# First group's query stack made by TensorE from early tiles, and its first maxima placed among the last expert, the turns and the query projections

### What does this kernel compute?

```python
x = x + xattn0(layernorm(x), ctx)        # linear cross-attention over 4096 context tokens
x = x + relative_attention(layernorm(x))
x = x + moe(layernorm(x))                # u + 2 shared experts + top 2 of 8 routed experts
x = x + cross_attention(layernorm(x), ctx, mask)   # <- the change is at the start of this one
x = x + attention_with_rope_and_mlp(x)
x = x + attention_and_moe(x)

def cross_attention(q, kv, key_padding_mask):      # q 4 x 256 x 256, kv 4 x 4096 x 256, 16 heads of 16
    Q = q @ Wq + bq                                # split into heads
    K, V = split(kv @ Wkv + bkv)
    attn = softmax(where(mask, -inf, Q @ K.T * scale))
    return (attn @ V) @ Wo + bo
```

### Which lines change?

The stack of group 0's queries is no longer laid by DMAs from the projections of all tokens. The first two tiles (batch 0) are normalised as soon as they are complete, turned, and multiplied by a weight whose columns already stand in the stacked order (`wq1`, prepared by VectorE during the mixture of experts); ScalarE and VectorE make high and low parts and the mask row in place. The last expert's second layer is opened up tile by tile, in PSUM banks 2 and 3 instead of the pair banks: three tiles, the early turn, a fourth tile, the product for the stack, and then four tiles with a unit of group 0's first pass behind each. Further units stand between the turns of the remaining queries and between their 4 projections: 13 maxima in all are issued before the plain run of them on VectorE. The keys of group 0 are loaded once the routed experts' last block is out, no longer after the last residual tile; the placement of the key tiles in memory is changed for that. The projections for all tokens stay, for the other groups.

```diff
@@ -146,6 +146,18 @@
         r_w = wb[:, 0:3072].rearrange("p (w k n) -> p w k n", w=6, k=KT)
         l_w = wb[:, 0:2048].rearrange("p (w k n) -> p w k n", w=4, k=KT)
 
+        q1_stack = wb[:, 3072:3328].bitcast(F16).rearrange("p (r n) -> p r n", r=2)
+        wq1 = wb[:, 3328:3840].rearrange("p (k r n) -> p k r n", k=KT, r=2)
+        q1_cols = wb[:, 3840:3852]
+        q1_loaded = wb[:, 3852:3856].rearrange("p (r c) -> p r c", c=2)
+        q1_bias = q1_loaded[:, :, 0]
+        q1_high_bias, q1_low_bias = (q1_cols[:, 2 * i:2 * i + 2] for i in range(2))
+        q1_low_scale, q1_sign, q1_mask_row, q1_stacked = (q1_cols[:, i:i + 1] for i in range(6, 10))
+        tok_flat = tok[:, :, :].rearrange("p t d -> p (t d)")
+        q1_xT = tok_flat[:, 0:512].rearrange("p (k n) -> p k n", k=KT)
+        q1_low = tok_flat[:, 512:1024].rearrange("p (r n) -> p r n", r=2)
+        q1_high = tok_flat[:, 1024:1280].bitcast(F16).rearrange("p (r n) -> p r n", r=2)
+
 
         s_tokens = sem("tokens_loaded")
         s_start = sem("constants_loaded")
...
@@ -425,7 +437,8 @@
             junk3 = sb("junk3", [P, D], F32, sc)
 
             w_f = [sb(f"w_f{i}", [P, WPIECES, 512], F32, sc) for i in range(2)]
-            w_part = [[sb(f"w_{part}{i}", [P, WPIECES, 512], F16, sc) for i in range(2)] for part in ("hi", "lo")]
+            w_slot = [[sb(f"w_{part}{i}", [P, WPIECES, 512], F16, sc) for part in ("hi", "lo")] for i in range(2)]
+            w_part = [[w_slot[i][c] for i in range(2)] for c in range(2)]
             b_1 = [sb(f"b_1{i}", [P, HM], F32, sc) for i in range(4)]
 
             x_part = [sb(f"x_s_{part}", [P, KT, NTOK], F16, sc) for part in ("hi", "lo")]
...
@@ -516,10 +529,13 @@
         with ExitStack() as sc:
             q_hi = sb("q_hi", [P, KT, NTOK], F16, sc)
             q_lo = sb("q_lo", [P, KT, NTOK], F16, sc)
-            kst = [sb(f"kst{i}", [P, 2, S2], F16, sc) for i in range(NBK)]
-            qs = [sb(f"qs{i}", [P, 2, S], F16, sc) for i in range(NBK)]
+            kst_1 = sb("kst1", [P, 2, S2], F16, sc)
+            qs = [q1_stack] + [sb(f"qs{i}", [P, 2, S], F16, sc)[:, :, :] for i in range(1, NBK)]
+            sb("beside_first_keys", [P, 320], F32, sc)
+            kst = [sb("kst0", [P, 2, S2], F16, sc), kst_1] + [sb(f"kst{i}", [P, 2, S2], F16, sc) for i in range(2, NBK)]
             vst = [sb(f"vst{i}", [P, CH, GH * HV], F32, sc) for i in range(2)]
-        norm3 = Norm()
+        norm3a, norm3b = Norm(tiles=2), Norm(tiles=T - 2)
+        first_turn = Turn(u, [(q1_xT, None, None)], jobs=1)
         turn3 = Turn(u, [(xT, None, None)])
         s_qx = sem("cross_q_product")
         s_qxh = sem("cross_q_high")
...
@@ -717,14 +733,11 @@
             eng.wait_ge(s_mst, 16 * (H // GH))
 
 
-        def first_queries(eng, e):
-            for r, src in enumerate((q_hi, q_lo, q_hi)):
-                for p in range(2):
-                    at, frm = HALF * e + HD * r, 2 * HD * p + HD * e
-                    eng.dma_start(qs[0][at:at + HD, p, :], src[frm:frm + HD, 0, 0:S]).then_inc(s_q[0], 16)
-
         def query_rows(g):
-            return 32 + 96 * (g // NBK + 1) + (96 if g % NBK == 0 else 0)
+            return 32 + 96 * (g // NBK + (0 if g % NBK == 0 else 1))
+
+        HIDDEN_DONE, BLOCKS_OUT = hidden_before(JOBS), out_before(JOBS - 1)
+        LAST_OUT = [bank[2][:, 0:D], bank[3][:, 0:D]]
 
         @block.sync
         def _(sp):
...
@@ -761,6 +774,11 @@
                     sp.dma_start(wkv[:, :, :], a["wkv"].rearrange("(k p) n -> p k n", p=P)).then_inc(s_wkv, 16)
                     sp.dma_start(wqo_x[:, 0], a["wq_x"].rearrange("(k p) n -> p k n", p=P)).then_inc(s_wkv, 16)
                     sp.dma_start(wqo_x[:, 1], a["wo_x"].rearrange("(k p) n -> p k n", p=P)).then_inc(s_wkv, 16)
+                    at = COL_AT["L1_xattn_bq"][0]
+                    for h in range(GH):
+                        src = a["cols"][h * HD:(h + 1) * HD, at:at + 2].rearrange("(o f) c -> o f c", o=1)
+                        sp.dma_start(q1_loaded[HALF * (h % 2):HALF * (h % 2 + 1), h // 2, :],
+                                     src.to_broadcast([4, HD, 2])).then_inc(s_wkv, 16)
 
             sp.wait_ge(s_pool, 2)
             sp.dma_start(ones_scr.rearrange("o (p n) -> (o p) n", p=P), ones[:, :]).then_inc(s_xz, 16)
...
@@ -888,16 +906,15 @@
                     sp.dma_start(kst[i][at:at + 3, :, :],
                                  ones_scr.rearrange("o (p n) -> o p n", p=2).to_broadcast([3, 2, S2])).then_inc(s_q[i], 16)
 
-            sp.wait_ge(s_x, 3 * T)
+            sp.wait_ge(s_w2, BLOCKS_OUT)
             sp.wait_ge(s_xz, 32)
             load_keys(0, 0)
             load_keys(0, 1)
             one_rows(0)
-            sp.wait_ge(s_init4, NBK)
-            sp.wait_ge(s_qxl, 1)
-            first_queries(sp, 0)
+            sp.wait_ge(s_x, 3 * T)
+            sp.wait_ge(s_init4, NBK - 1)
             for k in range(KT):
-                sp.wait_ge(s_qxl, 2 * (k + 1))
+                sp.wait_ge(s_qxl, 2 + 2 * (k + 1))
                 for part, src in enumerate((q_hi, q_lo)):
                     for g in range(2):
                         sp.dma_start(q_scr[:, 2 * k + g, part].rearrange("b f q -> f b q"),
...
@@ -1232,31 +1249,30 @@
             def out_bank_free(n):
 
                 last = n - 4
-                blocks = out_before(1), out_before(JOBS - 1)
-                if last >= blocks[1]:
-                    pe.wait_ge(s_acc, last + 1 - (blocks[1] - blocks[0]))
-                elif last >= blocks[0]:
-                    pe.wait_ge(s_yb, last + 1 - blocks[0])
+                if last >= out_before(1):
+                    pe.wait_ge(s_yb, last + 1 - out_before(1))
                 elif last >= 0:
                     pe.wait_ge(s_acc, last + 1)
 
             def second_layer(q):
-                w_hi, w_lo = w_part[0][q % 2], w_part[1][q % 2]
                 low_parts_done(pe, (q, 1))
                 if q == 0:
                     pe.wait_ge(s_logs, 1)
                 for t in range(out_tiles(q)):
-                    n = out_before(q) + t
-                    pe.wait_ge(s_hlo, hidden_before(q) + (t // 4 + 1) * HM)
-                    out_bank_free(n)
-                    at = t * P if shared(q) else (q % 2) * BLK + t * P
-                    for m in range(HM):
-                        wc = slice(m % 2 * D, (m % 2 + 1) * D)
-                        for h_, w in ((0, w_hi), (0, w_lo), (1, w_hi)):
-                            last = pe.matmul(out_bank(n), hid_part[h_][:, m, at:at + P],
-                                             w[:, WPIECES // 2 + m // 2, wc], start=(m == 0 and h_ == 0 and w is w_hi),
-                                             stop=(m == HM - 1 and h_ == 1))
-                    last.then_inc(s_w2, 1)
+                    out_bank_free(out_before(q) + t)
+                    out_tile(q, t, out_bank(out_before(q) + t))
+
+            def out_tile(q, t, to):
+                w_hi, w_lo = w_part[0][q % 2], w_part[1][q % 2]
+                pe.wait_ge(s_hlo, hidden_before(q) + (t // 4 + 1) * HM)
+                at = t * P if shared(q) else (q % 2) * BLK + t * P
+                for m in range(HM):
+                    wc = slice(m % 2 * D, (m % 2 + 1) * D)
+                    for h_, w in ((0, w_hi), (0, w_lo), (1, w_hi)):
+                        last = pe.matmul(to, hid_part[h_][:, m, at:at + P],
+                                         w[:, WPIECES // 2 + m // 2, wc], start=(m == 0 and h_ == 0 and w is w_hi),
+                                         stop=(m == HM - 1 and h_ == 1))
+                last.then_inc(s_w2, 1)
 
             def ranks():
 
...
@@ -1310,21 +1326,7 @@
                     second_layer(q - 1)
             second_layer(NBLK)
             first_layer(JOBS - 1)
-            second_layer(JOBS - 1)
-
-
-            pe_turn(pe, turn3, tiles_ready(norm3))
-            turned(pe, turn3)
-            for m in range(KT):
-                for half in range(2):
-                    job = 2 * m + half
-                    if job >= 2:
-                        pe.wait_ge(s_qxl, job - 1)
-                    for k in range(KT):
-                        last = pe.matmul(bank[2 + job % 2], wqo_x[:, 0, k, m * P:(m + 1) * P],
-                                         xT[:, k, half * 512:(half + 1) * 512], start=(k == 0), stop=(k == KT - 1))
-                    last.then_inc(s_qx, 1)
-            pe.wait_ge(s_qxl, 4)
+            low_parts_done(pe, (JOBS - 1, 1))
 
 
             ring = Ring()
...
@@ -1332,6 +1334,9 @@
             def first_pass(g, i):
 
                 p, qt, kb = product_of(i)
+                if i == 0 and g == 0:
+                    pe.wait_ge(s_qxl, 2)
+                    pe.wait_ge(s_yb, BLK // P * NBLK)
                 if i == 0:
                     pe.wait_ge(s_q[g % NBK], query_rows(g))
                 if i % (PAIRS // 2) == 0:
...
@@ -1373,10 +1378,80 @@
```

(186 more changed lines are left out.)

### Where does the old version spend its time?

The page is one execution under the profiler, slowest core; times in us unless marked ns, Lnnn a source line. Parts: engine busy times, 40 slices in busy tenths (PEclk is TensorE's granted clock), DMA queues, the critical chain, the costliest instruction groups (busy, mean ns, idle before and its releaser), DMA issues.

```text
span 1905.7 us, 35069 instructions
## 1 busy us (share of the span) xinstructions
PE 1652.7 (87%) x14028; PEld 899.7 (47%) x14028; DVE 1345.5 (71%) x2072; ACT 1094.5 (57%) x1962; POOL 276.3 (14%) x248
## 2 busy tenths in 40 slices
PE   6988868999798999866999999999999678786877
PEld 4666655666567888521333333333333332462352
DVE  5333344380466898659999999999992588747768
ACT  4312112888644887312999999999999306421620
POOL 3323002898330000300000000000000000000000
PEclk9999979999898999965999999999999788897978
DMA  8224011999633765257334533543310081018000
GB/s 328 74 82 128 1 45 35 294 295 296 208 106 124 246 222 199 68 83 135 65 61 79 101 62 62 90 91 61 64 46 2 8 111 48 1 44 119 21 1 23
DMA packets 144751, 196.64 MB, mean 103 GB/s; under 512 B 34550, under 2 KB 109960, under 8 KB 140328
## 3 DMA queue, kind: packets, MB, share of 16 engines
q1 hardware_dynamic: 142668, 190.02, 38.6%
q0 software_dynamic: 1728, 4.33, 0.7%
q10 hardware_dynamic: 192, 0.05, 0.0%
HBM read 142.94 MB, written 51.00 MB: 102 GB/s over the span
## 4 chain that ended last, share of the span: by engine, by line
PE 43%; DVE 42%; issue 4%; POOL 4%; DMA 3%; ACT 3%; SPq 1%; another core or an unknown queue 1%; ACTq 0%; DVEq 0%; POOLq 0%
DVE mx_part L2247 28%; PE bank L1214 5%; PE pair L1256 5%; DVE mx L2366 3%; PE bank L1067 2%; PE pair L1182 2%; PE pair L1169 2%; PE bank L1358 2%; PE pair L1417 2%; POOL k_part L2604 2%; PE bank L1111 2%; PE bank L252 2%; PE pair L1576 2%; PE bank L310 2%; POOL c_lo L2591 1%
## 5 line engine op out<-in xcount | busy, mean ns | idle before, releaser
L1776 ACT ACTIVATE pexp_all<-bank 128x512 f32<-128x512 f32 x1024 | 551.9, 595 | 85.6 <-PE bank L1372 72.2
L2247 DVE TENSOR_REDUCE mx_part<-pair 128x2 f32<-128x1024 f32 x512 | 582.9, 1213 | 4.4 <-PE pair L1344 2.2
L1358 PE MATMUL bank<-pexp_all,vst 128*17 128x256 f32 x4096 | 321.3, 386 | 5.9 <-issue 5.9
L1344 PE MATMUL pair<-kst,qs 49*128 49x512 f16 x1024 | 209.8, 406 | 32.8 <-DVE mx_part L2247 28.4
L1372 PE MATMUL bank<-qs,kst 52*128 52x256 f16 x2048 | 203.0, 271 | 0.0
L1344 PEld LDWEIGHTS pair<-kst,qs 49*128 49x128 f16 x1024 | 50.3, 93 | 262.1 <-DVE mx_part L2247 215.8
L1372 PEld LDWEIGHTS bank<-qs,kst 52*128 52x128 f16 x2048 | 120.6, 95 | 56.8 <-ACT pexp_all L1776 18.4
L1794 ACT ACTIVATE pexp_all<-bank 128x512 f32<-128x512 f32 x128 | 67.6, 595 | 115.3 <-PE bank L1480 115.0
L1358 PEld LDWEIGHTS bank<-pexp_all,vst 128*17 128x17 f32 x4096 | 68.6, 95 | 114.4 <-issue 104.8
L1707 ACT ACTIVATE hid_f<-bank,b 128x256 f32<-128x256 f32 (+1 forms) x152 | 78.6, 519 | 49.8 <-PE bank L1214 34.1
L1256 PE MATMUL pair<-w_hi,hid_hi 128*128 128x256 f16 x368 | 101.1, 275 | 2.5 <-DVE w_lo L2069 1.4
(11 more groups left out here) (339 smaller groups left out, 3097.9 us busy)
## 6 DMA issues: line engine op xcount, KB each, us to landing
w_f<-in_w_all SPq DMA_DIRECT2D x34, 1024.0 KB, 5.7
kst<-k_scr SPq DMA_DIRECT2D x192, 128.0 KB
v_scr<-v_st SPq DMA_DIRECT2D x64, 272.0 KB, 3.2
vst<-v_scr SPq DMA_DIRECT2D x16, 1088.0 KB, 5.8
ctx_sb<-in_ctx SPq DMA_DIRECT2D x16, 1024.0 KB, 5.0
cT<-in_ctxT SPq DMA_DIRECT2D x32, 512.0 KB, 5.4
k_scr<-k_part SPq DMA_DIRECT2D x128, 128.0 KB, 3.5
x_slots<-zeros SPq DMA_DIRECT2D x1, 3840.0 KB, 21.1
```

The costliest lines, as they stand in the source:

```text
L1344: last = pe.matmul(pair[n % 2][:, e * 512:(e + 1) * 512], qs[g % NBK][rws, p, qt * P:(qt + 1) * P], kst[g % NBK][rws, p, kb * 512:(kb + 1) ...
L1358: last = pe.matmul(bank[3][32 * h:32 * h + HV, 0:S], vst[g % 2][:, c, h * HV:(h + 1) * HV], unit_exp[n % NUE][:, p * S:(p + 1) * S], start ...
L1776: act.activation(unit_exp[n % NUE], bank[SCORE_BANKS[n % 3]], ACT.Exp, scale=SCALE).then_inc(s_exp, 1)
L2247: dve.tensor_reduce(mx_part[:, :, 2 * p + qt, kb], pair[n % 2][:, :].rearrange("p (e k) -> p e k", e=2), X_AXIS, ALU.max).then_inc(s_mx, 1)
```

### How fast was the old version?

| | before |
|---|---|
| time, median of 3 | 1895.56 us |
| span of the profiled execution | 1905.7 us |
| TensorE (PE) busy | 1652.7 us, 87% |
| VectorE (DVE) busy | 1345.5 us, 71% |
| ScalarE (ACT) busy | 1094.5 us, 57% |
| GpSimd (POOL) busy | 276.3 us, 14% |
| `group_max` (L2247), 512 reductions | 582.9 us busy, 4.4 us idle just before them |
| exponentials of the second pass (L1776), 1024 | 551.9 us busy, 85.6 us idle before them |
| chain that ended last | PE 43%, DVE 42% |

### Faster or slower?

Run time went up by 0.55%.

The changed kernel takes 1905.46 us (median of 5 runs, 1899.02 to 1914.99) against 1895.56 us (5 runs, 1888.50 to 1896.73): 1.0055 times, with a 95% interval of 1.0036 to 1.0075. It is slower by 0.36 to 0.75%, about 10 us.

A forecast was written before the change was run, and what follows sets the result against it. TensorE, then VectorE's maxima, were taken as the limit. 13 us gained, less 1 to 2 us for small VectorE operations and 1 to 2 for DMA, led to 1885.5 us, range 1879 to 1895.

The forecast's parts named there:

- whatever is reduced before the old start is taken from the end: Group 0's first maxima on VectorE: 13 reductions run ahead of the plain stream, 13 x 1.135 = 14.8 us.
- 1 to 2 us to DMA: Deduction from the 13 us gained: 1 to 2 us go to DMA.
- the place of the old start: VectorE starts maxima at 843.6 us before the change, so the fourteenth reduction started at 858.4 us.
- The gain of 13 us: Fourteenth reduction at 858.4 us before, against four projections reached at 845 us after: 13 us gained.
- the delay of the projections: Last expert tile at about 823.5 us, remaining norm 830.5, four maxima amid turns 835, four projections 845.
- VectorE's slack of 0.5 us per expert tile: Last expert's tiles: VectorE has only 0.5 us of slack per tile, so four maxima there delay it.
- their 1.135 us per maximum: VectorE is the limit from the start of maxima: 24 reductions take 27.24 us, 1.135 us each.
- The strongest way to the other side: Last expert: key loads lengthen TensorE's stalls by 15 us or lower its clock; about 1900 us; slower overall given 0.11.

### Why was the prediction wrong?

The prediction was 1885.5 us, 10 us faster; the kernel became about 10 us slower (1905.46 against 1895.56 us, ratio 1.0055, interval 1.0036 to 1.0075).

**The main cause.** The second pass of group 0 needs two things: 43 maxima taken, and the maxima of group 0 laid as rows into the query stack by DMAs. In the changed kernel VectorE had its 43 maxima at 869.1 us and then stood 12.22 us for those rows. Their data were ready at 858.9 us, but SyncE's queue issues in order, and ahead of them stood the loads of keys and queries of groups 1 and 2, which wait for the projections of all tokens. The queue got to the rows at 863.1 us and had issued them at 869.2 us, and they landed at 880.6 us, with the DMA engines 81 to 96% busy. With only these stores moved ahead of group 2's loads the changed kernel took 1891.53 us, 0.9987 times before (0.9965 to 1.0009): the second pass started 11.7 us sooner, counted from the store of the last routed block of the mixture of experts, and the median fell by 13.9 us. The rows were then issued the moment they were ready and landed at most 2.8 us after the last issue, against 11.4 us. So 4.2 us of the delay were the turn in the queue, and at least 8.6 us the longer landing. The same move in the kernel before gave 0.9999 times (0.9981 to 1.0018), so the queue's order became a cost only through the change. The Trainium skill, DMA: Bandwidth & Descriptors, section "Queues, rings and completion order", says that each DMA engine consumes the descriptors of a ring in ring order. The long landing right behind the bulk loads agrees with that; whether it was this order or the load on the engines as such, no run here separates.

In sum, from one trace of each kernel and counted from that store, the second pass started 10.5 us later than in the kernel before with the same move made (126.4 against 115.9 us): 11.7 us for the rows, less 1.2 us that the whole rearrangement gained.

**The step that failed first: "whatever is reduced before the old start is taken from the end".** The sum followed the maxima alone and put 1 to 2 us to DMA; the rows took 11.7 us. The change makes the maxima rows earlier and the projections later, and everything behind the projections on the queue too: the last low part of the queries was done 78.2 us after the last routed block's store, against 65.7 us in the kernel before with its stores moved. The rows caught up with loads that used to be ahead of them by a wide margin: in the profile before, the queue was free at 872.3 us and the rows came at 883.0.

**The second failed step: the place of the old start.** The gain of 13 us was counted from maxima that start at 843.6 us, 77.4 us after that store. That execution was no typical one: TensorE had stood some 13 us in the last expert's first layer, with no releaser that the trace names, and its span of 1905.7 us lies above all 25 runs timed later (1888.07 to 1901.38). In an undisturbed trace of the kernel before (with the stores moved, which changes no time) the start is at 66.2 us. The fourteenth maximum then starts at 66.2 + 14.8 = 81.0 us there. In the changed kernel 12 maxima were done when the plain run began at 78.1 us, so its fourteenth starts 1.1 us later, at 79.2 us: 1.8 us gained on the maxima, not 13. With the wait for the rows taken away, the second pass came 115.9 - 114.7 = 1.2 us sooner, which agrees. The prediction had that fourteenth maximum at 845 us, 78.8 us after the store, and it came at 79.2. This is luck: the forecast was built on the late TensorE of that one execution, which the changed kernel's did not have, and this made up for delays that were put too small.

**The third: the delay of the projections, and in it VectorE's slack of 0.5 us per expert tile.** The prediction put the last expert tile 5.4 us later than in the profile before (823.5 against 818.1 us) and the last projection some 2 us later (about 845 against 842.9 us). They came 13.6 us (56.8 against 43.2 us after the store) and 12.5 us later. The slack was the wait for a late TensorE. Undisturbed, the tiles are bound by VectorE from the moment the gather lands: one every 2.16 us without a gap. So nearly all new work on VectorE, and every wait it gets, goes to the end. How the early maxima were spent can be read from the changed kernel with its maxima put back behind the projections (1.0037 times before, 1.0017 to 1.0056):

- The early norm and the stack alone put off the last tile's statistics from 43.2 to 53.4 us after that store, 10.2 us. TensorE stands 4.0 us for the normalised tiles, the next tile takes it 4.29 us instead of 2.62, and VectorE waits 4.20 us for it and 1.40 us for ScalarE's copies. In the profile after, the granted clock was 1.00 while TensorE stood and 0.50, the lower level of 1.2 GHz, for the next 3.2 us; then it was back at 1.00:

```profile
789.64 0.66 PE L1392 MATMUL bank<-ident,u 128*128 128x128 f32 x4 [4.04 <-DVE u L2335]
```

```profile
786.00:789.60 3.60, 0.00 (x0) 0.00 (x0) 3.30 (x12) 0.20 (x1) 0.00 (x0) 1.00 0.00 0
790.30:793.50 3.20, 3.20 (x17) 2.28 (x16) 0.20 (x1) 0.60 (x1) 0.00 (x0) 0.50 0.00 0
794.60:798.00 3.40, 3.40 (x25) 2.92 (x25) 1.67 (x4) 1.65 (x4) 0.00 (x0) 1.00 0.00 0
```

- 6.6 us come back behind it (65.7 - 43.2 = 22.5 us from the last statistics to the last low part, against 69.3 - 53.4 = 15.9), where ScalarE no longer issues six DMAs for group 0's queries between two projections, 4.1 us of the old chain.
- The four maxima among the expert tiles put off the statistics by another 3.4 us (56.8 against 53.4), the eight among turns and projections the low part by the rest of the 78.2 - 69.3 = 8.9 us.

Together 3.6 + 8.9 = 12.5 us of delay, for the 12 maxima taken by then, 12 x 1.135 = 13.6 us. That is why hardly anything was gained even without the wait for the rows.

**What was right.** The first passes and their 1.135 us per maximum are the limit of this stage once they run (the plain run of 20 took 22.70 us). The strongest way to the other side, in which key loads beside the gather lengthen TensorE's stalls by 15 us or lower its clock through the second product, did not happen: with the keys beside it the gather let VectorE start 26.0 us after that store, 25.8 without, and no such stall showed in the three traces of changed kernels; in the profile after the granted clock was 1.00 from 775 us to the early norm and again from 794.6 to 806 us, with the 3.2 us at 0.50 between them. The time came out on that side for another reason.

**What stays open.** From the first exponential to the last one of this attention the five traces take 589.2 to 590.3 us, so what the rearrangement does to the time shows up to the first exponential. For the changed kernel that is 10.5 us, where its median says 10. The changed kernel with all its first maxima put back behind the projections is 7 us slower than before by its median (interval 3 to 11), while its second pass starts only 118.5 - 115.9 = 2.6 us later; the rest is not located. The small VectorE operations that prepare the columns, ahead of that stage, are busy 2.3 us, and no run shows how much of this reaches the end. Single executions of one kernel also differ by 7 to 17 us, and their time goes with the mean granted clock: of the 25 runs of the kernel before the shortest, 1888.07 us, had 0.928 and the longest, 1901.38 us, 0.920. The ten runs with the stores moved had a mean of 0.926, the kernel before 0.924. By a straight line through time and clock of all 60 runs, an estimate, they would at equal clock be 10 us faster than the changed kernel and 1 us slower than the kernel before. So the 13.9 us are in part a luckier draw of clocks, and the 11.7 us of the trace are the better size for the wait. What TensorE waited for in the profiled execution before was not found.

### What carries over to other kernels?

When work is pulled ahead, follow every consumer of its end, not only the engine that does it: here the maxima were in time, and their rows waited behind loads that the same change had made later. Where a queue holds bulk loads for later and a small store for now, issue the small one first; here that started the next stage 11.7 us sooner. Before a gain is counted from one trace, look whether its execution lies within the timed runs, and read the slack of an engine from a stretch in which its partner is not late: here a gain of 13 us shrank to about 1 us.

### What did the runs show of the hardware?

TensorE's standing in the last expert's first layer (pieces of 4.22, 5.61 and 2.82 us with an unknown releaser, while GpSimd's indirect gather ran) showed in one of two traces of kernels with the old code and in none of three of the changed ones, though the changed kernels load 1.5 MB of keys in the same stretch. In the profile after the DMA engines were 91% busy or more from 755 to 775 us, and TensorE was busy without a gap. The eight small stores of maxima rows take 6.08 us to issue; right behind bulk loads they landed 11.4 us after the last issue, and at most 2.8 us after it where the queue had stood idle before them. After TensorE had stood 4.04 us its granted clock fell from 1.00 to 0.50 for 3.2 us, and the 24 products in that time took 4.29 us instead of 2.62.
